# A two-layer network on one core: norms finished by the next stage, a four-slot gated scan, and an earlier exponent

## The diff under test

Mamba and experts no longer finish their norms: Mamba writes the centred sum into resid, experts the plain sum, which is centred already. The stage that reads it (cross attention, gated scan) computes one variance and from it two scale factors, one for the plain norm and one for the two norms in a row. Where x was added by a matmul with cen, VectorE now adds it. In cross attention the context and latent tokens of a sequence lie side by side, so that one matmul makes the values of both. The gated scan has four slots in flight, and the sigmoid is 0.5 + 0.5 tanh(x / 2). In Mamba the softplus of the next chunk is done in earlier steps. In experts POOL's exponent stands ahead of the last sums.

```diff
 # mamba, TensorE: body
-                        if s == 4 and not last:
+                        if s == 3 and not last:
                             dtp(i + 1)
...
-                        if s == 7 and not last:
-                            softsum(i + 1, 1 - q, 0)
-                            softsum(i + 1, 1 - q, 1)
-                        if s == 8 and not last:
-                            softsum(i + 1, 1 - q, 2)
-                        if s == 9 and not last:
-                            softsum(i + 1, 1 - q, 3)
-                        if s == 11 and not first:
+                        if s == 6 and not last:
+                            for part in range(4):
+                                softsum(i + 1, 1 - q, part)
+                        if s == 10 and not first:
                             centre(i - 1, i + 1 if last else i + 2)
-                        if s == 12 and not first:
-                            variance(i - 1)
 # mamba, ScalarE
-                def squares(n):
+                def centred(n):
                     act.wait_ge(s_xc, n + 1)
...
-                    act.activation(sq[:], B_, ACT.Square)
-                    act.activation(xo[:], B_, ACT.Copy).then_inc(s_xo, 1)
+                    act.activation(g["resid"][:, cols(n)], B_, ACT.Copy).then_inc(s_xo, 1)
...
-                        if s == 0 and not (isinstance(i, int) and i < 2):
-                            rsqrt(i - 2)
...
-                        if s == 5 and not last:
+                        if s == 4 and not last:
                             rows(i + 1)
+                        if s == 6 and not last:
+                            absolutes(i + 1)
                         if s == 7 and not last:
-                            absolutes(i + 1)
+                            exponential(i + 1)
+                            for h in range(HALF):
+                                relu(i + 1, h)
                         if s == 8 and not last:
-                            exponential(i + 1)
-                            relu(i + 1, 0)
+                            lost_part(i + 1)
                         if s == 9 and not last:
-                            relu(i + 1, 1)
-                        if s == 10 and not last:
-                            lost_part(i + 1)
-                        if s == 11 and not last:
                             logarithm(i + 1, 1 - q)
                         if s == 12 and not last:
                             step_copy(i + 1, 1 - q)
-                        if s == 15 and not first:
-                            squares(i - 1)
+                        if s == 12 and not first:
+                            centred(i - 1)
 # mamba, VectorE
-                        if s == 3 and not (isinstance(i, int) and i < 2):
-                            normed(i - 2)
...
-                        if s == 14:
+                        if s == 13:
                             gated(i, q, 0)
 # cross attention
-                    PE.done(pe.matmul(pX[u][:, 1, :], g["cen"][:], xs[u][:], start=True, stop=True), u, "cenL")
...
-                    for k in range(2):
-                        mm = pe.matmul(pX[u][k * S:(k + 1) * S, 2 + b // 4, (b % 4) * 128:(b % 4 + 1) * 128],
-                                       cn[u][:, k, b * S:(b + 1) * S], W["xwkv"][:, 128:256], start=True, stop=True)
-                    return mm
+                    return pe.matmul(pX[u][:, 2 + b // 4, (b % 4) * 128:(b % 4 + 1) * 128],
+                                     cn[u][:, b, :, :].rearrange("p k t -> p (k t)"), W["xwkv"][:, 128:256], start=True, stop=True)
...
-                    pe.matmul(pX[u][:, 3, :], g["cen"][:], xs[u][:], start=True, stop=False)
-                    PE.done(pe.matmul(pX[u][:, 3, :], wo[:], ao[u][:], start=False, stop=True), u, "out")
+                    PE.done(pe.matmul(pX[u][:, 3, :], wo[:], ao[u][:], start=True, stop=True), u, "out")
...
+                def inverse_latents(it, u):
+
+                    await_(act, PE, u, it, "varL")
+                    A_.done(act.activation(rs[u][:, 1, :], pX[u][:, 3, :], ACT.Ln, bias=g["eps2"][:], scale=1.0 + EPS), u, "lnL")
+                    A_.done(act.activation(rs[u][:, 2, :], pX[u][:, 3, :], ACT.Ln, bias=g["eps"][:]), u, "lnR")
+                    await_(act, A_, u, it, "lnR")
+                    A_.done(act.activation(rs[u][:, 1:3, :], rs[u][:, 1:3, :], ACT.Exp, scale=-0.5), u, "rsL")
...
+                def add_input(it, u):
+                    await_(dve, PE, u, it, "out")
+                    V_.done(dve.scalar_tensor_tensor(xo[u][:], pX[u][:, 3, :], cb[:], xs[u][:], ALU.add, ALU.add), u, "xo")
 # experts, POOL
                         totals(it, u, 2)
+                        exponent(it, u)
                         totals(it, u, 3)
-                        exponent(it, u)
 # experts: variance (PE), square, Ln and Exp (ACT) and the product (DVE) of the norm are gone
-                        V_.done(dve.scalar_tensor_tensor(xo[u][:], pX[u][:, 0, :], cb[:], xs[u][:], ALU.add, ALU.add), u, "xo")
+                        V_.done(dve.scalar_tensor_tensor(g["resid"][:, cols(it * 2 - 2 + u)], pX[u][:, 0, :], cb[:], xs[u][:], ALU.add, ALU.add), u, "xo")
 # gated scan
-                        a = act.activation(lam[u][:, h, :], pX[u][:, h, :], ACT.Sigmoid, bias=W["rbdt"][:, h:h + 1])
+                        a = act.activation(lam[u][:, h, :], pX[u][:, h, :], ACT.Tanh, bias=half_b[:, h:h + 1], scale=0.5)
...
-                    pe.matmul(pX[u][:, 2, :], g["cen2"][:], xs[u][:], start=True, stop=False)
...
+                    PREV.done(dve.scalar_tensor_tensor(x, x, 2.0, rsi[u][:, 1, :], ALU.mult, ALU.mult), u, "x")
...
+                    V_.done(dve.tensor_scalar(lam[u][:], lam[u][:], 0.5, 0.5, ALU.mult, ALU.add), u, "lam")
...
+                    V_.done(dve.tensor_tensor(xo[u][:], pX[u][:, 2, :], g["resid"][:, cols(it * 2 + u)], ALU.add), u, "xo")
 # gated scan, ScalarE: slot
+                    if "C" in parts:
+                        gates(it - 1, u)
+                    if "D" in parts:
+                        squares(jt - 1, v)
                     if "B" in parts:
                         inputs(jt, v)
+                    act.preload_act_table_set("natural_log_exp_and_others")
                     if "A" in parts:
-                        act.preload_act_table_set("natural_log_exp_and_others")
                         scale(it, u)
-                    if "B" in parts:
-                        gates(jt, v)
-                    if "C" in parts:
-                        act.preload_act_table_set("natural_log_exp_and_others")
-                        inverse(it - 1, u)
-                over_slots(act, slot)
+                    if "D" in parts:
+                        inverse(jt - 1, v)
+                over_four(act, slot)
```

More of the change, by code:

```diff
@@ L132, in mamba @@
         s_xre = sem("s_xre")
[L133 to L136, removed]
+        s_conv, s_res0, s_res, s_xdbl, s_dtp, s_sum, s_xc, s_ysum = (
+            sem("s_" + n) for n in "conv res0 res xdbl dtp sum xc ysum".split())
+        s_dA, s_u, s_z, s_hi, s_rl, s_ab, s_ex, s_one, s_lost, s_ln, s_dtc, s_xo = (
+            sem("s_" + n) for n in "dA u z hi rl ab ex one lost ln dtc xo".split())
         s_dbu, s_hcP = sem("s_dbu"), sem("s_hcP")
-        s_scan, s_hcD, s_dtu, s_yz, s_x1 = (sem("s_" + n) for n in "scan hcD dtu yz x1".split())
+        s_scan, s_hcD, s_dtu, s_yz = (sem("s_" + n) for n in "scan hcD dtu yz".split())
         ld = g["in"]
@@ L770, in cross @@
         st = Stage(nc, ctx, "x",
-                   pe="cenC cenL varC varL kC qk msC ms v sim pT av out vout",
-                   act="sqC sqL lnC rsC lnL rsL sqkC gkC sqk gq gk lnkC rskC lnk rsk vs exp pT av sqo ln rs",
-                   dve="xs hatC affC hatL affL gdC gd knC qn mb mask max sub sum rec pn norm",
+                   pe="cenC varC varL kC qk msC ms v sim pT av out vout",
+                   act="sqC sqL lnC rsC lnL lnR rsL sqkC gkC sqk gq gk lnkC rskC lnk rsk vs exp pT av sqo ln rs",
+                   dve="hatC affC hatL affL xs gdC gd knC qn mb mask max sub sum rec pn xo norm",
                    pool="")
@@ L780, in cross @@
         sq, rs = st.two("sq", [128, 3, CH]), st.two("rs", [128, 3, CH])
-        cn = st.two("cn", [128, 2, CH])
+        cn = st.two("cn", [128, SEQ, 2, S])
         qk = st.two("qk", [128, 3, CH])
@@ L787, in cross @@
         pr, pT = st.two("pr", [128, SEQ, 128]), st.two("pT", [128, 2, CH])
-        ao = st.two("ao", [128, CH])
+        ao, xo = st.two("ao", [128, CH]), st.two("xo", [128, CH])
         s_cin = [st.sem(f"cin{u}") for u in range(2)]
@@ L822, in context_keys @@
                     await_(pe, V_, u, it, "affC")
-                    PE.done(pe.matmul(pX[u][:, 0, :], W["xwkv"][:, 0:128], cn[u][:, 0, :], start=True, stop=True), u, "kC")
+                    PE.done(pe.matmul(pX[u][:, 0, :], W["xwkv"][:, 0:128], cn[u][:, :, 0, :], start=True, stop=True), u, "kC")
```

(131 more changed lines are left out.)

75 lines of the change are left out of this document (25 added, 50 removed).

## The program it belongs to

```python
x = _layernorm(x + mamba(x))                    # 256 inner channels, 16 states, conv of 4, softplus steps
x = _layernorm(x + cross_attention(ctx, x))     # 2 heads of 64; keys from the context and from x
x = _layernorm(x + experts(x))                  # 4 heads, top 8 of 512 product-key experts, and a gated MLP
x = _layernorm(x + gated_scan(x))
x = _layernorm(x + context_experts(x, ctx))     # gelu(x ctx^T) * (x ctx^T), times ctx
x = _layernorm(x + moe(x))                      # 8 experts, top 2, and a shared one

def gated_scan(x):                              # returns x + y, so x enters its norm twice
    h = x * rsqrt(mean(x * x) + 1e-5) * w_norm
    u, z = split(h @ W_in.T); u = silu(u)
    lam = sigmoid(u @ W_dt.T + b_dt)
    s_t = lam_t * s_(t-1) + (1 - lam_t) * u_t   # over the 64 tokens of a sequence
    return x + (s * silu(z)) @ W_out.T
```

## Where the time went without the edit

| what | value |
|---|---|
| median of 3 runs | 2826.13 us |
| the profiled execution: time, span | 2827.05 us, 2825.0 us |
| busy in the span: PE, DVE, ACT, POOL | 2328.8, 1892.1, 1688.8, 1092.6 us |
| Mamba, 100 to 900 us: PE, DVE, ACT, POOL busy | 658.49, 704.21, 511.09, 710.31 us |
| cross attention, 1050 to 1300 us: PE, DVE, ACT busy | 208.38, 140.71, 164.65 us |
| of it, the centring of x (L814, L883) and the value matmuls (L842) | 13.9, 12.4 and 24.1 us in 11 chunks |
| experts, 1460 to 1900 us: PE, DVE, ACT, POOL busy | 359.46, 294.14, 275.65, 185.28 us |
| one slot of the experts, from the transposes at 1502.22 to those at 1540.17 us | 37.95 us |
| gated scan, 2080 to 2200 us: PE, DVE, ACT busy | 105.66, 68.39, 103.12 us |
| of it, the centring of x (L1441) | 10.1 us in 9 chunks |

### Profiler output for the unedited kernel

How to read it: one execution, slowest core, us unless ns; L and a number is a source line. 1 busy time by engine, 2 the same in 40 slices (tenths; PEclk the granted TensorE clock), 3 DMA queues, 4 the chain that set the end, 5 groups by cost and what they waited for, 6 DMA issues and landing times. The chain is left out here.

```text
span 2825.0 us, 28084 instructions
## 1 busy us (share of the span) xinstructions
PE 2328.8 (82%) x8116; PEld 994.1 (35%) x8116; DVE 1892.1 (67%) x3399; ACT 1688.8 (60%) x2443; POOL 1092.6 (39%) x468
## 2 busy tenths in 40 slices
PE   5787888888788588888678888888788877999998
PEld 2222222222222134444344444444333344444443
DVE  2888888888888845555366666766455535666665
ACT  3665666666666466666466655666488765444444
POOL 2888989889898800000144444434200000000000
PEclk9788998989888889999799999999899989999999
DMA  4565556555564210000000000000100030000000
GB/s 113 115 131 113 116 113 132 112 120 115 118 134 108 61 36 12 11 11 7 0 1 1 0 0 0 0 0 0 35 0 0 0 120 1 12 8 11 7 11 11
DMA packets 65527, 133.97 MB, mean 47 GB/s; under 512 B 16896, under 2 KB 18240, under 8 KB 65344
## 3 DMA queue, kind: packets, MB, share of 16 engines
q1 hardware_dynamic: 65472, 133.30, 20.3%
HBM read 60.90 MB, written 5.24 MB: 23 GB/s over the span
## 5 line engine op out<-in xcount | busy, mean ns | idle before, releaser
L537 POOL TENSOR_TENSOR dbu<-rep,bcs 128x1024 f32<-128x1024 f32 x256 | 603.3, 2387 | 58.7 <-DMA rep<-dtd 58.6
L1154 POOL TENSOR_TENSOR f_total<-f_S 128x2048 f32<-128x2048 f32 x64 | 230.9, 3618 | 741.3 <-ACT f_S L1294 488.2
L338 PE MATMUL pY<-hc,add 128*32 128x512 f32 x1024 | 305.8, 692 | 156.4 <-POOL hc L546 88.4
L610 DVE TENSOR_TENSOR_SCAN dA<-dA,dbu 128x1024 f32<-128x1024 f32 x160 | 365.1, 2282 | 26.2 <-ACT dA L408 15.3
L408 ACT ACTIVATE dA<-rep,nega 128x504 f32<-128x504 f32 x512 | 326.5, 669 | 51.2 <-DVE hs L610 44.2
L1761 PE MATMUL g_ps<-g_xs,gw_w 128*128 128x512 f32 x576 | 271.6, 594 | 0.5 <-ACT g_rs L1835 0.5
L1343 DVE SCALAR_TENSOR_TENSOR f_val<-f_total,f_best,f_val 128x512 f32<-128x512 f32 (+1 forms) x256 | 177.2, 748 | 138.7 <-ACT f_val L1273 138.7
L546 POOL TENSOR_TENSOR hc<-hs,bcs 128x1024 f32<-128x1024 f32 x96 | 226.4, 2358 | 93.2 <-DVE hs L610 93.0
L610 DVE TENSOR_TENSOR_SCAN hs<-dA,dbu 128x1024 f32<-128x1024 f32 x96 | 218.9, 2281 | 19.0 <-ACT dA L408 19.0
L1206 PE MATMUL f_ps<-eye,f_val 128*128 128x128 f32 x1024 | 150.9, 311 | 89.9 <-DVE f_hm L1314 78.9
L1822 ACT ACTIVATE g_sa<-g_ps,gw_b 128x512 f32<-128x512 f32 x144 | 98.7, 685 | 204.5 <-PE g_ps L1761 203.7
(11 more groups left out here) (304 smaller groups left out, 4135.6 us busy)
## 6 DMA issues: line engine op xcount, KB each, us to landing
rep<-dtd SPq DMA_DIRECT2D x512, 128.0 KB, 2.4
bcs<-rows_out SPq DMA_DIRECT2D x128, 256.0 KB, 6.2
xin<-in_xT SPq DMA_DIRECT2D x16, 256.0 KB, 8.0
xre<-in_xT SPq DMA_DIRECT2D x16, 256.0 KB, 2.6
x_cin<-in_ctxT SPq DMA_DIRECT2D x16, 256.0 KB, 2.5
e_cT<-in_ctxT SPq DMA_DIRECT2D x16, 256.0 KB, 3.2
e_cr<-in_ctxrow SPq DMA_DIRECT2D x16, 256.0 KB, 3.6
out<-g_res SPq DMA_DIRECT2D x16, 256.0 KB, 2.0
```

The lines of the kernel that those rows point to most:

```text
L338: mm = pe.matmul(pY[c4 * BLKD:(c4 + 1) * BLKD, h, :], add4[:], hc[s % 4][:, j, :], start=False, stop=(qd == QUADS - 1), skip_group_check=True)
L537: pool.tensor_tensor(dbu[s % 4][:], rep[cp % 2][:, :, 1, :], bcs[q][:, qd, None, 0, :].to_broadcast([128, 2, CH]), ALU.mult).then_inc(s_db ...
L610: dve.tensor_tensor_scan(flat(dA[k] if here else hs[pool_before(s) % 2]), flat(dA[k]), flat(dbu[s % 4]), 0.0, ALU.mult, ALU.add).then_inc( ...
L1154: P_.done(pool.tensor_tensor(grid(total[c][:]), S_[u][:, 0, t, 0:ROWS].unsqueeze(3).to_broadcast([128, PKH, ROWS, NK]), S_[u][:, 1, t, :]. ...
```

## A guess before measuring

The prediction named no single bound: stages run one after the other, so gains add. Experts 65, Mamba 45, gated scan 20 and cross attention 15 us sum to 145, shaded to 130: 2696 us, range 2635 to 2765 us.

## Timing with the edit

Change in run time: -6.3%.

The changed kernel takes 2647.98 us (median of 4 runs, 2645.38 to 2649.69) against 2827.32 us before: ratio 0.9366, 95% interval 0.935 to 0.9382. The profiled execution took 2645.38 us, with a span of 2643.6 us.

A forecast was written before the change was run, and what follows sets the result against it.

The forecast's parts named there:

- Experts, forecast 65 us: Experts: moving one sum behind POOL's exponent starts it some 3.5 us sooner, dropped norm frees 0.7 us; sixteen slots, 65 us.
- Mamba, forecast 45 us: Mamba: earlier softplus sums and one dropped product save up to 4.6 us a chunk; counted 2.8 us, 45 us in 16.
- the deduction: Mamba: ScalarE's work squeezed into fewer steps delays decays, so 2.8 us a chunk is counted of up to 4.6 us.
- the dropped norm: Mamba: dropping one 0.7 us product, counted within the saving of up to 4.6 us a chunk.
- Gated scan, forecast 20 us: Gated scan: fewer table loads and no centring matmul, less added work, give 1.5 us a chunk, less 4 us: 20 us.
- two of ScalarE's four table loads go: Gated scan: of four table loads a chunk, 1.28 us each, two were to go.
- Cross attention, forecast 15 us: Cross attention: TensorE loses about 3.5 us of 22.7 us a chunk, not all limiting; ScalarE gains 1.1 us: 15 us.
- The shading from 145 to 130 us: Whole kernel: the summed gain of 145 us was cut to 130 us, since shortened waits often reappear elsewhere.

## Afterwards

### Why the prediction was right, and where its terms were off

The forecast was 2696 us, faster, within 2635 to 2765; the kernel took 2647.98, against 2827.32 before. The main cause of the outcome is the order in which work is issued in two stages, not the work that was removed: the earlier softplus in Mamba and the earlier exponent in the experts, put into the old kernel alone with every norm kept, take it from 2827.1 to 2704.8 us, 122.4 of the 179.3 us of the whole change. By the traces, Mamba got 66.5 us shorter by that and the experts 54.5 us.

- **Experts, forecast 65 us, measured 64.9 (589.0 to 524.1 us from the first to the last transposes).** The reading was that ScalarE's 4.32 us wait for POOL's small exponent lies on the path, that one 3.6 us sum can be moved behind it, and that the norm adds 0.7 us a slot. This held, in its mechanism and in its terms. With the exponent put back alone the kernel took 2700.59 us, 52.6 us more, where 16 times 3.5 us is 56; the norm's share is 10.4 to 11.6 us, where 16 times 0.7 is 11.2. The wait was on the path because the chain behind it (exponentials, VectorE's products, the gated product) ends in the next transposes, on which TensorE had waited 4.83 us.
- **Mamba, forecast 45 us, measured 62.3 (914.9 to 852.6 us from the first to the last sum over states).** The forecast was 4.6 us a chunk, 3.9 of them VectorE's wait for the softplus sums and 0.7 a product of the norm, less 1.8 us (29 us in 16 chunks), because ScalarE's softplus work, squeezed into fewer steps, would delay the decays. The wait was read rightly: the earlier softplus, in the old kernel with every norm kept, made Mamba 66.5 us shorter, where 16 times 3.9 us is 63. The step that failed was the deduction: in that run VectorE's scans wait 7.5 us in 300 us, less than the 10.9 us for decays before, so the squeezed softplus does not delay the decays. They do come late after the whole change (16.9 us of waits for them), from another cause. The copy of the centred sum was moved to step 12, right behind the work that lets the centring start, so ScalarE, which runs its list in order, stands 4.1 us a chunk before it, with the next decays behind. With the centring, its copy and the gated product in their old steps, all else as changed, that wait is gone and the kernel took 2621.72 us; the three were not moved apart from one another. The whole change thus hides a loss of 26.3 us in Mamba. That this is close to the 29 us deducted is luck. The term that was too small is the dropped norm, for which only VectorE's product was counted: 22.1 us with the softplus early and the centring late (12.8 us with all of Mamba's old steps), where 16 times 0.7 is 11. So the 62.3 us are 66.5 by the softplus and 22.1 by the dropped norm, less the 26.3; these shares hold for this order of adding the parts, and in another they differ.
- **Gated scan, forecast 20 us, measured 34.7 over its own projections (40.1 up to the MoE, the code of the stage between unchanged).** The step that failed was that two of ScalarE's four table loads go. One goes, 1.28 us, and not by the tanh: with sigmoid in its place the kernel took 2648.68 us, no different. By the order of the list, both groups of logarithms and exponentials now stand behind one load. What the sum left out, and what made the gain larger all the same, was ScalarE's idle time: before, it waited 9.7 us in 120 us for TensorE's average between the square and the logarithm, and 4.6 us for the projections. In a chunk ScalarE was busy 103.12 / 120 of 13.54 us, so idle 1.9 us; after the change it is idle 0.15 us of 11.25. No run has the change with fewer than four slots, so that the four slots are what removed this is read from the trace and not shown by itself. That ScalarE bounds the stage after the change is shown: one table load more a slot made the stage 20.0 us longer, 1.25 us a slot. The Trainium skill, "ScalarE: Activation LUTs", section "What ACT_TABLE_LOAD costs", gives about 1283 ns for a load and, with a drain behind it, about 2.66 us for every switch to a different set. The trace agrees with the first, with a mean of 1283 ns; of the drain the 1.25 us a slot show nothing.
- **Cross attention, forecast 15 us, measured 10.5 (438.8 to 428.3 us), with 3.2 more at its start.** Here the forecast was nearly right by its sum and not by its reason, that TensorE loses about 3.5 us of work a chunk. In the kernel with the two orders alone, which runs the old code in this stage, the same stretch took 430.5 us, 8.3 less than before, with a mean granted clock of 0.95 over its main part against 0.93. The new code took 427.1 to 430.0 us in six kernels, so only about 2 us are shown to belong to it. TensorE's busy time fell from 19.6 to 18.1 us a chunk (busy share times the chunk's 23.6 and 23.1 us), not by 3.5, while the granted clock fell to 0.90; how much of the difference is the clock's is not shown. Why the old code runs faster in another kernel stays open.
- **The shading from 145 to 130 us** for waits that come back elsewhere had the wrong sign for the whole: the measured gain is 179.3 us. One wait did come back, the 4.1 us before the copy, but the terms for the gated scan and the dropped norm in Mamba were too small by more.

### What to carry to other kernels

On an engine that runs its list in order, look for a small instruction that others wait for and that stands behind long ones that nobody waits for yet, and follow its chain to the limiting engine: moving it takes no extra work, and here two moves of that kind, of the exponent and of the softplus, gave two thirds of the gain. The same rule cuts the other way: a copy issued right behind the work that releases its producer blocks its whole engine, so put it some steps later, where its input is long done. When a change has many parts, time the parts: this one contained a loss of 26.3 us that the good total hid.

### What was not expected of the hardware

- **VectorE's first product of a slot in the experts takes twice its time beside POOL's sum.** In the timeline after the change it starts at 1517.46 and takes 1.42 us; the next products take 0.74. POOL's last sum runs from 1514.71 to 1518.33, and the product ends at 1518.88, 0.55 us after it. In the kernel with the two orders alone POOL's sum ends at 1523.83 and the product, begun at 1522.96, at 1524.38, again 0.55 us after it. With the exponent put back POOL's sum is over before, and the first product takes 0.75 us:

```profile
1538.65 0.75 DVE L1306 SCALAR_TENSOR_TENSOR f_val<-f_total,f_best,f_val 128x512 f32<-128x512 f32 x1 [7.25 <-ACT f_val L1242]
```

The same holds in 15 slots of the changed kernel, where that product takes 1.42 to 1.50 us; before the change none of these products took over 0.754 us. The earlier exponent thus pays some 0.7 us a slot for running the last sum beside VectorE. The Trainium skill, "SBUF — State Buffer", section "SBUF: two separate sides", says that POOL and a VectorE operation with two SBUF inputs lock a shared pair of ports for a whole instruction, so that the other one waits; these rows agree. VectorE's product in Mamba, which has one of its two inputs in PSUM, takes 1224 ns there, beside a POOL that is busy 285 of 300 us, and a product of the same size takes 1225 ns in the gated scan, where POOL is idle.

- **TensorE's granted clock decides part of a slot, and the wait ahead alone does not tell it.** Before the change 16 transposes behind a wait of 4.83 us took 3.56 us, at a mean granted clock of 0.53, near the lower level of 1.2 GHz; in the slot shown after it, behind 1.99 us, they took 1.96 us at 1.00, the level of 2.4 GHz. But one slot earlier, at 1487.63, behind a wait of 2.02 us, they took 3.05 us at 0.61, and the next 16 took 3.48 us at 0.55. After the change the transposes take 2.5 to 3.6 us in ten of 16 slots and 1.96 or 1.97 us in six, behind waits of 1.9 to 2.0 us in all but the first. In the experts' stage the mean granted clock is 0.94 before and after the change and 0.99 with the two orders alone; in Mamba it is 0.87 before and after, and 0.92 with the centring late. So the order of the work moves the clock as well as the waits; what sets it from slot to slot stays open.
